# Layer-norm sums in four 32-column groups, row work on 256 columns, full-array spread of the rows

**Profile.** The page is one execution under the profiler, slowest core; times in us unless marked ns, Lnnn a source line. Parts: engine busy times, 40 slices in busy tenths (PEclk is TensorE's granted clock), DMA queues, the critical chain, the costliest instruction groups (busy, mean ns, idle before and its releaser), DMA issues.

```text
span 2949.7 us, 51533 instructions; the slowest of 8 cores (2943.7 to 2949.7 us)
## 1 busy us (share of the span) xinstructions
PE 2798.4 (95%) x16344; PEld 1255.6 (43%) x16664; DVE 2051.1 (70%) x3180; ACT 1305.4 (44%) x2496; POOL 219.3 (7%) x366
## 2 busy tenths in 40 slices
PE   1899999999999999999999999999989999999999
PEld 0344444444444444444444444444433444444444
DVE  2567777777667677777677777677775777777775
ACT  1434444444345544445554445544444444444442
POOL 0000000000000111110111110111111000000000
PEclk9999999999999999999999999999999999999999
DMA  9658565445521233322333322334345544444442
GB/s 190 139 113 189 144 141 131 117 111 130 125 59 39 66 79 85 85 60 61 66 78 85 85 62 59 70 73 85 85 114 155 129 129 103 126 129 104 125 129 86
DMA packets 218545, 305.44 MB, mean 104 GB/s; under 512 B 78000, under 2 KB 127152, under 8 KB 217264
## 3 DMA queue, kind: packets, MB, share of 16 engines
q0 software_dynamic: 79776, 134.31, 23.4%
q1 hardware_dynamic: 138512, 167.81, 20.1%
HBM read 243.42 MB, written 109.05 MB: 119 GB/s over the span
## 4 chain that ended last, share of the span: by engine, by line
PE 90%; DVE 3%; DMA 3%; issue 3%; ACT 0%; DVEq 0%; another core or an unknown queue 0%; POOL 0%; ACTq 0%; POOLq 0%; SPq 0%
PE P L395 90%; DMA s_xb<-x 2%; DVE s_msq L855 1%; DVE s_st L1026 1%; DVE s_xk L890 0%; DMA s_kT<-s_k 0%; DVE s_xres L920 0%; DVE s_tr L910 0%; DMA x<-s_xa 0%; DMA s_xa<-x 0%; DVE s_xr L894 0%; ACT s_xsq L671 0%; DVE s_xn L927 0%; DVE s_xb L866 0%
## 5 line engine op out<-in xcount | busy, mean ns | idle before, releaser
L395 PE MATMUL P<-s_xk,s_W_wkf 128*128 128x512 bf16 x1986 | 461.2, 382 | 20.4 <-DVE s_xk L890 7.5
L395 PE MATMUL P<-s_kact,s_W_wvf 128*128 128x512 bf16 x2015 | 448.3, 381 | 11.3 <-DVE s_tr L910 9.5
L395 PE MATMUL P<-s_xr,s_W_wr 128*128 128x512 bf16 x2013 | 445.3, 379 | 1.9
L700 ACT ACTIVATE s_kr<-P 128x512 bf16<-128x512 f32 x256 | 151.6, 592 | 478.6 <-PE P L395 471.9
L910 DVE SCALAR_TENSOR_TENSOR s_tr<-P,s_s 128x512 bf16<-128x512 f32 x256 | 176.4, 692 | 241.9 <-PE P L395 231.5
L395 PEld LDWEIGHTS P<-s_kact,s_W_wvf 128*128 128x128 bf16 x2048 | 201.0, 98 | 253.3 <-issue 14.3
L395 PEld LDWEIGHTS P<-s_xk,s_W_wkf 128*128 128x128 bf16 x2048 | 193.6, 98 | 265.8 <-issue 48.8
L395 PEld LDWEIGHTS P<-s_xr,s_W_wr 128*128 128x128 bf16 x2048 | 200.3, 98 | 241.6 <-issue 0.2
L1026 DVE TENSOR_TENSOR s_st<-P,s_mask 128x512 bf16<-128x512 f32 x256 | 164.9, 686 | 198.3 <-PE P L395 198.3
L988 DVE TENSOR_TENSOR_SCAN s_lam<-s_resetm,s_la 128x512 f32<-128x512 bf16 x128 | 156.4, 1222 | 169.0 <-ACT s_la L761 168.8
L671 ACT ACTIVATE s_xsq<-s_xb 128x512 bf16<-128x512 bf16 x384 | 210.6, 620 | 105.2 <-DMA s_xb<-x 105.2
(11 more groups left out here) (95 smaller groups left out, 3406.1 us busy)
## 6 DMA issues: line engine op xcount, KB each, us to landing
s_xres<-x SPq DMA_DIRECT2D x64, 1024.0 KB, 8.4
s_xb<-x POOLq DMA_DIRECT2D x96, 512.0 KB, 8.3
x<-s_xres SPq DMA_DIRECT2D x32, 1024.0 KB, 6.9
s_xa<-x POOLq DMA_DIRECT2D x128, 256.0 KB, 3.6
x<-s_xa POOLq DMA_DIRECT2D x128, 256.0 KB, 3.6
o<-s_xres SPq DMA_DIRECT2D x32, 1024.0 KB, 5.0
s_W_wkf<-wkf POOLq DMA_DIRECT2D x1, 2048.0 KB, 28.7
s_W_wr<-wr POOLq DMA_DIRECT2D x1, 2048.0 KB, 48.1
```

The lines of the kernel that those rows point to most:

```text
L395: return e.matmul(*args, skip_group_check=True, **kw)
L700: e.activation(kr[m % 2][:], P[n % 6][:, :], AF.Relu).then_inc(evF[n % 6], 1)
```

**Old kernel.**

- time, median of 3 runs: 2956.1 us
- profiled execution, span of the slowest core: 2949.7 us
- spans of the 8 cores in it: 2943.7 to 2949.7 us
- TensorE matmul busy: 2798.4 us, 95%
- VectorE busy: 2051.1 us, 70%
- ScalarE busy: 1305.4 us, 44%
- chain that ended last: PE 90%, DVE 3%, DMA 3%, issue 3%
- granted TensorE clock, mean of the core: 0.996 to 0.997 of full

**Computes.**

```python
def ffn(x):                        # token shift: x_prev is the token before
    xr, xk = mix(mu_r, x, x_prev), mix(mu_k, x, x_prev)
    return sigmoid(xr @ W_r.T) * (square(relu(xk @ W_k.T)) @ W_v.T)

x = x + 0.5 * ffn(layernorm(x))
x = x + attn(layernorm(x))         # projections q, k, v, g; recurrence in chunks;
                                   # layernorm of its result y; projection Wo
x = x + 0.5 * ffn(layernorm(x))    # x: (32, 2048, 1024)
```

**Change tried.** The matrices `onesneg` and `onespos` become 32 columns wide, and each block is summed by four matmuls of 256 columns: the values of tokens 0 to 255 into partitions 0 to 31 of `PL`, those of tokens 256 to 511 into partitions 32 to 63, the squares likewise into 64 to 95 and 96 to 127. Each sum stands in 32 equal rows. The row work on ScalarE and VectorE goes over 64 partitions x 256 columns in place of 1 x 512. `ems` and `eps_` are 128 partitions x 256 with the lower half zero, and each is spread by two matmuls of 256 columns with a 128x128 matrix `selr[h]` that is one in row 32h and zero elsewhere. A few set-up instructions are added.

```diff
-    ems = at("ems", TW, BF16, o + 2 * KB, 1)
-    eps_ = at("eps", TW, BF16, o + 3 * KB, 1)
-    msq = at("msq", TW, F32, o + 4 * KB, 1)
+    ems = at("ems", HW, BF16, o + 2 * KB)
+    eps_ = at("eps", HW, BF16, o + 2 * KB + 512)
+    selr = [at(f"selr{h}", 128, BF16, o + 3 * KB + 256 * h) for h in range(2)]
+    onesneg = at("onesneg", 32, BF16, o + 3 * KB + 512)
+    onespos = at("onespos", 32, BF16, o + 3 * KB + 576)
+    msq = at("msq", HW, F32, o + 4 * KB, 64)
...
-                    mm(PL[0:1, :], onesneg[:], src[:, tile(j)], start=(j == 0), stop=(j == NJ - 1))
-                    i = mm(PL[64:65, :], onespos[:], squares[:, tile(j)], start=(j == 0), stop=(j == NJ - 1),
-                           tile_position=(0, 64))
+                    for g, (ones, buf) in enumerate([(onesneg, src), (onesneg, src),
+                                                     (onespos, squares), (onespos, squares)]):
+                        t = TW * j + HW * (g % 2)
+                        i = mm(PL[32 * g:32 * g + 32, 0:HW], ones[:], buf[:, t:t + HW],
+                               start=(j == 0), stop=(j == NJ - 1), tile_position=(0, 32 * g))
                 i.then_inc(t_stat, 1)
+
+            def spread(rows):
+
+                for h in range(2):
+                    i = mm(PL[:, HW * h:HW * h + HW], selr[h][:], rows[:, :], start=True, stop=True)
+                return i
...
-                mm(PL[:, :], ones1b[:], ems[:, :], start=True, stop=True).then_inc(t_fb1, 1)
+                spread(ems).then_inc(t_fb1, 1)
...
-                mm(PL[:, :], ones1b[:], eps_[:, :], start=True, stop=True).then_inc(t_fb2, 1)
+                spread(eps_).then_inc(t_fb2, 1)
...
             def ln_mean(L):
                 e.wait_ge(t_stat, L + 1)
-                e.copy(ems[:, :], PL[0:1, :]).then_inc(a_ems, 1)
-                e.activation(msq[:, :], PL[0:1, :], AF.Square).then_inc(a_sq, 1)
+                e.copy(ems[0:64, :], PL[0:64, 0:HW]).then_inc(a_ems, 1)
+                e.activation(msq[:, :], PL[0:64, 0:HW], AF.Square).then_inc(a_sq, 1)
 
             def ln_rstd(L):
                 e.wait_ge(v_var, L + 1)
                 e.activation(msq[:, :], msq[:, :], AF.Ln, bias=epsb[:]).then_inc(a_ln, 1)
                 e.wait_ge(a_ln, L + 1)
-                e.activation(eps_[:, :], msq[:, :], AF.Exp, scale=-0.5).then_inc(a_ep_row, 1)
+                e.activation(eps_[0:64, :], msq[:, :], AF.Exp, scale=-0.5).then_inc(a_ep_row, 1)
...
-                e.tensor_tensor(msq[:, :], PL[64:65, :], msq[:, :], ALU.subtract).then_inc(v_var, 1)
+                e.tensor_tensor(msq[:, :], PL[64:128, 0:HW], msq[:, :], ALU.subtract).then_inc(v_var, 1)
...
-            e.memset(ones1b[:], 1.0).then_inc(s_memset, 1)
+            for h in range(2):
+                e.memset(selr[h][:], 0.0).then_inc(s_memset, 1)
+            e.wait_ge(s_memset, 4)
+            for h in range(2):
+                e.memset(selr[h][32 * h:32 * h + 1, :], 1.0).then_inc(s_memset, 1)
+            e.memset(ems[:], 0.0).then_inc(s_memset, 1)
+            e.memset(eps_[:], 0.0).then_inc(s_memset, 1)
```

More of the change, by code:

```diff
@@ L17 @@
 TW = 512
+HW = TW // 2
 CT = 128
@@ L166, in build_program @@
     vecs = at("vecs", 64, F32, o + 512)
-    ones1b = at("ones1b", 128, BF16, o + 768, 1)
     A1 = at("A1", 2 * 4, F32, o + 1024)
@@ L171, in build_program @@
     betab = at("betab", 8, BF16, o + 1184)
-    onesneg = at("onesneg", 1, BF16, o + 1216)
-    onespos = at("onespos", 1, BF16, o + 1248)
-    epsb = at("epsb", 1, F32, o + 1280, 1)
+    epsb = at("epsb", 1, F32, o + 1280, 64)
     oneb = at("oneb", 1, F32, o + 1312)
@@ L594, in outputs @@
                 i.then_inc(t_y, 1)
-            e.wait_ge(s_memset, 7)
+            e.wait_ge(s_memset, 12)
             xstats(0)
@@ L1073, in vector @@
             e.memset(resetm[:], 1.0).then_inc(s_memset, 1)
-            e.wait_ge(s_memset, 8)
+            e.wait_ge(s_memset, 13)
             e.memset(bt(resetm[:])[:, :, 0:1], 0.0).then_inc(s_memset, 1)
@@ L1097, in vector @@
             e.memset(hst[:], 0.0).then_inc(v_zero, 1)
-            e.wait_ge(s_memset, 9)
+            e.wait_ge(s_memset, 14)
             scan(0)
```

**Estimate beforehand.** TensorE, busy 95% of the span, was taken to bound the kernel. Sums 50, spreads 26 less 6, row work 9, less 3 for a returned wait, gave 76 us, of which 74 were kept: 2882 us, range 2868 to 2912.

**Outcome.** Change in run time: -2.2%.

The changed kernel takes 2889.5 us (median, 2889.0 to 2891.8) against 2956.1 us: the ratio is 0.9779, 95% interval 0.9764 to 0.9793, 66.6 us less.

What follows compares the result with a forecast made beforehand.

Steps and rivals of the forecast that it cites:

- Four groups run side by side, as two did: Layer-norm sums on TensorE: four groups of 256 columns, if side by side like two column groups, need half of 1.7 us.
- only two streams at once (2930 us): Layer-norm sums: if only two streams run together, the sums gain nothing, about 2930 us; no separate chance given.
- the serial one (3039 us): Layer-norm sums: groups run one after another, 0.43 us a block, about 3039 us; slower by over 0.2% had chance 0.04.
- 0.92 us for the sums, 0.8 us saved 64 times, 50 us: Eight blocks of sums per layer norm fall from 1.7 to 0.92 us, 64 times: 50 us less.
- The allowance of 0.115 us a block: Layer-norm sums: time allowed per block, with extra instructions included, 0.92 us in all.
- The matmul that spreads one row over the partitions pays 0.1 us on either side for the change of shape: Spreads on TensorE: full-array form drops about 0.1 us on either side, 0.4 us per layer norm, 26 us.
- what attention keeps: First spread in attention steps: other shapes stand beside it, so some 6 us of the 26 us stay.
- Half the columns take 0.3 us off the variance and 9 us off the wait for it: Row work: a 0.69 us instruction loses some 0.3 us, cutting TensorE's 22.4 us of waits in 34 places by about 9.
- A wait of about 0.1 us returns in the feed-forward steps, 3 us: Feed-forward steps: sums 0.8 us shorter use up the variance's 0.54 us lead over the spread; the wait costs 3 us.

**Why the prediction was right, and where its sum was off.**

The prediction was 2882 us (74 us less), in a range of 2868 to 2912; measured were 2889.5 us, 66.6 us less. The main cause of the outcome is the layer-norm sums: in four column groups they take 1.00 us (y) and 1.20 us (x) of TensorE in place of 1.82, 16 x 0.82 + 48 x 0.62 = 43 us in all, on an engine that holds 90% of the chain before and after. The sums alone, with spreads and row work undone, made the kernel 31 us faster. Of the other 12 us that run's trace shows 8 in the wait for the variance (0.57 us ahead of the first spread of a feed-forward step in place of 0.31, 32 times), which the shorter row work takes away; the rest is within its interval of some 6 us either way.

- **Four groups run side by side, as two did.** Right: the four matmuls of a block start within 0.01 us, and a block takes 0.109 us in place of 0.215. The time named for only two streams at once (2930 us) and the serial one (3039 us) are both refuted.
- **0.92 us for the sums, 0.8 us saved 64 times, 50 us.** This is the term that was mis-sized: 43 us. The allowance of 0.115 us a block fits the y sums (0.82 us saved). The 48 x sums fell behind in their last two blocks (0.18 and 0.23 us), because their blocks carry two semaphore waits where those of y carry one: with the second wait taken out of six of the eight blocks they took 0.99 us. On paper these 7 us are nearly the whole miss of 7.4 us. The kernel would hardly have had them: with that wait taken out it took 2885.3 us, 4 us less and not clear of noise, since in the feed-forward steps most of the saving went into the wait for the variance. Whether any tenth instruction in a block does the same as a wait was not tried. The Trainium skill ("TensorE: Matmul & The Clock Gate", in the table at its head) gives TensorE a queue of 64 instructions. Six blocks of four weight loads and four matmuls are 48 and eight are 64, so that figure by itself does not place the break behind the sixth block, and no run varied the queue.
- **The matmul that spreads one row over the partitions pays 0.1 us on either side for the change of shape; 20 us after what attention keeps.** Right in mechanism, and 16 to 17 us in size: the kernel before with the full-array spread alone gained 15.6 us, and the changed kernel with spreads over 64 rows lost 17.1 us. As 64 rows cost the same as one, it is the shape and not the single row. In the changed kernel the 3 us between 20 and 17 are the returned wait below, which takes the place of the entry of the feed-forward spread; in the full-array spread alone no such wait stands, its rows add up to some 19 us, and the 15.6 lie within its interval (some 11 to 22 us). The Trainium skill ("TensorEngine Tiling (Array Packing)", section Key Properties) says that a change of the tiling mode drains TensorE; the trace agrees as far as the cost goes, with 0.32 us for such a spread against 0.22 us.
- **Half the columns take 0.3 us off the variance and 9 us off the wait for it.** Right: 0.43 us in place of 0.69, and the wait fell from 22.4 to 14.2 us. But the worth of the row work was understated: doubled back to 512 elements, it cost 20 us and not the 9 of the attention wait, since in the feed-forward steps the shorter sums had used up the slack, and the longer variance, Ln and Exp delay both spreads there by 0.36 us together.
- **A wait of about 0.1 us returns in the feed-forward steps, 3 us.** Right in size, by luck: the median gap ahead of their first spread is 0.30 us where one without a wait is 0.22. The slack was read as the 0.54 us from the end of the variance to the spread, but a spread that waits starts 0.15 us after that end, so some 0.4 us were free. The returned wait stayed small because the sums came out longer than forecast. With the sums at 0.99 us, near the forecast, the gap was 0.48 us, a wait of 0.27 us or some 8 us in all.

The measured parts, 43 us for the sums, 17 for the spreads with the returned wait in it and 8 for the variance, add up to 68 us, against 66.6 in all.

**What to carry to other kernels.**

Reductions over partitions by a column of ones need only 32 columns of the array: split the tokens over four column groups, and pad a one-row broadcast to the full array, so that it costs no change of shape between full-array matmuls. When the producer on a bound engine gets shorter, look at the small chain that hangs on it in the same change; here the sums alone lost some 8 of their 43 us to a wait for the variance. Ask first what holds that chain. Here it was not the square, which ended 1.5 to 2.2 us ahead of the variance, but the work ahead of the variance in VectorE's program; to place the variance earlier there may take off part of the 14.2 us of waits that are left, which no run tried. Once a block lasts only 0.1 us, ask each wait once for all blocks it covers, and look for whether the gain then stops at the next wait: here it did, and the 4 us that it gave are not clear of noise.

**What the hardware showed that was not expected.**

- Blocks of four 256-column matmuls with one semaphore wait each kept 0.109 us; with two waits each the last two steps of eight blocks took 0.18 and 0.23 us, while the first six blocks kept the pace. Pairs of 512 columns, with the same two waits at 0.215 us, showed nothing of it.
- Row work depends on the columns and not on the partitions: the subtraction took 0.685 us over 1x512 and 0.694 us over 64x512, and 0.426 us over 64x256.
- A matmul over 64 rows between full-array ones pays as much as one over a single row: 0.32 us for 2 x 256 columns, against 0.22 us over all 128. The sums, 32 columns wide, still pay at their entry: the first of them starts 0.31 us after the full-array matmul ahead of it, before and after the change, where the next full-array matmul would start after 0.22.
